# State space prelude: convolutions from PSUM on VectorE and ScalarE, dt's row spread by its own weights, z projected first, small weights loaded ahead

## The chip, the cores and the metric

The kernel runs on the eight cores of one Trainium2 chip. Each core has one block of 128 tokens of one of two sequences to deliver and computes everything that this block needs by itself; the cores exchange nothing. The time of a run is the device time of its slowest core in microseconds (us). The engines are named as in the profile: PE (TensorE matmul), PEld (its weight load), DVE (VectorE), ACT (ScalarE), POOL (GpSimd), SP (SyncE, which here only issues DMAs).

## The reference, cut to what matters

Four layers follow each other: attention, a second attention with a mixture of experts, a state space layer, and a second mixture of experts. The change lies in the state space layer, ahead of its scan:

```python
xn = x * jax.lax.rsqrt(jnp.mean(x * x, axis=-1, keepdims=True) + EPS) * norm_w
xz = jnp.einsum('bld,ed->ble', xn, in_proj_w)             # 256 -> 2 x 512
x_inner, z = jnp.split(xz, 2, axis=-1)
xc = conv1d(x_inner, conv_w, causal, 4 taps, one filter per channel) + conv_b
xc = _silu(xc)
x_ssm = jnp.einsum('bld,ed->ble', xc, x_proj_w)           # 512 -> 16 + 16 + 1
dt = jax.nn.softplus(x_ssm[..., -1:] * dt_w[:, 0] + dt_b)
B_p, C_p = x_ssm[..., :16], x_ssm[..., 16:32]
A = -jnp.exp(A_log)
h = exp(dt*A) * h + (dt*xc) * B_p                         # for every token, 512 x 16 states
y = sum(h * C_p) + D * xc
out = (y * _silu(z)) @ out_proj_w.T + residual
```

(The convolution and the scan are abridged to one line each.)

## The kernel before, in words

The program is a row of blocks, one per layer part, each with its own instruction list for every engine; a barrier of all engines stands between two blocks. Inside a block, engines wait on counting semaphores only (`wait_ge` on one side, `then_inc` on the other), and each engine takes its list in the order of the code. No scheduler moves anything: the order of the source is the order of the run. The state space block (lines 1250 to 1624) runs from 376.8 us to about 502 us of the profiled core. Its tokens are the 512 of the sequence (`S`), its 512 channels are four tiles `m` of 128 (`KI`), its 16 states are `n` (`NS`). PSUM has eight banks of 128 x 512 fp32.

The prelude, up to the first decay of the scan, goes like this.

- PE turns the normed tokens (`nrm`, line 173) into banks 0 and 1. ACT and DVE bring them to SBUF, scaled, and split them into a high and a low part, `xh` and `xl` (lines 179 to 196): one half on ACT, one on DVE, first the scaled value, then the high part, then the difference.
- PE multiplies by the input weights, three products for each (high-high, low-high, high-low) and two k-tiles, for the four tiles of x_inner, into banks 2 to 5 (lines 1272 to 1274, 24 matmuls of 512 columns).
- ACT copies each tile to `xin` in SBUF (line 1373). DVE convolves tiles 0 to 2 there, one `tensor_scalar` and three `scalar_tensor_tensor` each (lines 1480 and 1483). PE convolves tile 3 with four matmuls against diagonal matrices `dtap`, which DVE makes first (lines 1472 and 1281). ACT applies silu (lines 1377 and 1383) into `xc`.
- DVE, PE and ACT wait on one semaphore, `c_loaded`, for all eight weight transfers of the block, `sel` (1 MB) and `wout` (512 KB) among them; SP issues them when the block begins (lines 1253 to 1256).
- PE projects `xc` to the 33 rows of B, C and dt (line 1288), DVE masks them (line 1492), PE spreads dt's row over 128 partitions with a selecting matrix `sel_step` (line 1292) and turns the B and C rows (line 1294). Only then come z's 24 matmuls of 128 columns (lines 1303 to 1305).
- DVE forms the argument of softplus for each tile (line 1496, into `dt`); ACT takes Abs, Exp and Ln of it (lines 1390, 1396, 1399, into `du`); DVE adds (line 1516) and runs a backward sum over time into `reach` (line 1521). Beside that, DVE splits B and C into three bf16 parts (lines 1499 to 1508), POOL forms `du` = dt * xc (line 1579), PE turns it (line 1318) and ACT copies it back (line 1419).
- ACT copies the last block of dt (line 1440), loads the table of Exp and starts the 64 decays of the scan (line 1431). In the scan ACT makes the decays, the copies of B (line 1406) and the diagonals (line 1414), DVE multiplies, sums and scans (lines 1531 and 1540), POOL multiplies by B and C (lines 1588 and 1596), PE drives and sums (lines 1332 and 1355). After its last decay ACT applies silu to z (line 1454).

## Time and profile before

| what | value |
|---|---|
| median of 3 runs | 537.63 us |
| the three runs | 534.76, 557.3, 537.63 us |
| the profiled execution, its own time | 535.34 us |
| its span on the slowest core (core 0) | 533.4 us |
| spans of the eight cores | 521.5 to 533.4 us |
| busy on core 0 | PE 431.8, DVE 354.8, ACT 283.1, POOL 209.8 us |

The profile is one execution; 1.94 us of its time lie outside the span of core 0. Times in all rows are microseconds from the start of that core's span. A busy share over the whole span says little here, since every layer has another limit. Matmuls are pipelined: the time from the start of one to the start of the next is what it costs, and its duration has a tail of its own. An fp32 matmul shows as two records.

### The profile page before, as it was taken

The page shows a single profiled execution, that of the slowest core. Times are in us where ns is not written, and L with a number is a line of the kernel's source. Part 1 is how long each engine was busy: PE and PEld are TensorE (multiplying, and loading weights), DVE is VectorE, ACT ScalarE, POOL GpSimd, SP SyncE. Part 2 cuts the span into 40 slices and gives each one's busy share as a digit, 9 for nine tenths or more (in the row PEclk, how much of TensorE's full clock was granted, in tenths as well). Part 3 has the DMA queues.
Part 4 walks back from the last instruction along what each step waited for, and adds up shares of the span by engine and source line. Part 5 has one row for each costly group of instructions (what it writes and reads, how often), then busy time and mean ns, then how long its engine had stood idle before and what let it go on. Part 6 is the DMA issues. An engine that isn't in the chain of part 4 may idle for free. (4 is left out here: it accounts for less than half of the span.)

```text
span 533.4 us, 7747 instructions; the slowest of 8 cores (521.5 to 533.4 us)
## 1 busy us (share of the span) xinstructions
PE 431.8 (81%) x2544; PEld 317.9 (60%) x2544; DVE 354.8 (67%) x793; ACT 283.1 (53%) x690; POOL 209.8 (39%) x172
## 2 busy tenths in 40 slices
PE   3999998758889989889898997996575377776596
PEld 1565665636677767677677885785423365553354
DVE  0566566466969889898895305677466788886421
ACT  1657658213555666656655421323237799997221
POOL 1000000308676667765773001225000879896000
PEclk9989889978989999999998998589588589999599
DMA  7700000021431111021000000400495000000000
GB/s 188 209 2 2 1 2 1 1 59 62 116 103 60 32 49 41 21 79 41 1 1 2 1 1 0 159 0 2 108 300 202 0 2 0 2 1 0 1 0 11
DMA packets 16028, 24.81 MB, mean 47 GB/s; under 512 B 4431, under 2 KB 8531, under 8 KB 15732
## 3 DMA queue, kind: packets, MB, share of 16 engines
q1 hardware_dynamic: 15988, 24.32, 15.1%
q8 instruction: 21, 0.34, 0.3%
q14 instruction: 19, 0.16, 0.1%
HBM read 24.18 MB, written 0.13 MB: 46 GB/s over the span
## 5 line engine op out<-in xcount | busy, mean ns | idle before, releaser
L800 ACT ACTIVATE b_pr<-psum,b_nmax 128x128 f32<-128x128 f32 (+1 forms) x64 | 33.7, 527 | 55.8 <-DVE b_nmax L867 55.6
L901 POOL TENSOR_TENSOR b_qk<-b_part 128x512 f32<-128x512 f32 x32 | 43.2, 1354 | 40.1 <-DVE b_part L850 40.0
L1332 PEld LDWEIGHTS psum<-c_diag,c_duT 128*128 128x128 f32 x256 | 32.3, 204 | 31.0 <-ACT c_diag L1414 24.8
L1332 PE MATMUL psum<-c_diag,c_duT 128*128 128x128 f32 x256 | 35.2, 293 | 19.0 <-ACT c_diag L1414 13.6
L867 DVE TENSOR_REDUCE b_nmax<-psum 128x1 f32<-128x128 f32 (+1 forms) x64 | 31.3, 490 | 27.7 <-PE psum L666 26.5
L850 DVE SCALAR_TENSOR_TENSOR b_part<-psum,b_bqk,b_rope 64x512 f32<-64x512 f32 x64 | 48.0, 750 | 2.1
L875 DVE TENSOR_SCALAR b_pr<-b_pr,b_rsum 128x128 f32<-128x128 f32 (+1 forms) x64 | 47.7, 746 | 2.3
L909 POOL TENSOR_TENSOR b_qk_l<-b_qk,b_qk_h 128x512 fp32r<-128x512 f32 x32 | 41.1, 1297 | 15.4 <-ACT b_qk_h L785 11.8
L1588 POOL TENSOR_TENSOR c_dbu<-c_du,c_bs 128x512 f32<-128x512 f32 x32 | 40.3, 1279 | 7.1 <-ACT c_bs L1406 6.4
L635 PE MATMUL psum<-xh,b_wqk_h 128*128 128x512 f32 x64 | 29.0, 453 | 15.9 <-DVE b_part L850 11.4
L518 DVE TENSOR_REDUCE a_nmax<-psum 128x2 f32<-128x256 f32 (+3 forms) x32 | 26.3, 822 | 21.4 <-PE psum L345 21.0
L558 POOL TENSOR_TENSOR b_wqk_l<-b_wqk,b_wqk_h 128x512 fp32r<-128x512 f32 x2 | 2.5, 1264 | 96.3 <-ACT b_wqk_h L469 96.3
L458 ACT ACTIVATE a_pr<-psum,a_nmax 128x128 f32<-128x128 f32 (+3 forms) x64 | 33.1, 524 | 5.9 <-DVE a_nmax L518 5.4
L704 PE MATMUL psum<-b_wo,b_attT 128*128 128x256 f32 x128 | 30.7, 390 | 2.2 <-ACT b_attT L778 2.2
L354 PE MATMUL psum<-ident,a_pr 128*128 128x128 f32 x160 | 26.3, 299 | 4.6 <-DVE a_prT L525 4.5
L674 PE MATMUL psum<-ident,b_pr 128*128 128x128 f32 x160 | 28.6, 277 | 0.0
L663 PE MATMUL psum<-b_qk_h 128*128 128x128 f32 (+1 forms) x64 | 26.0, 407 | 2.9 <-POOL b_qk_l L909 2.9
L846 DVE SCALAR_TENSOR_TENSOR b_part<-psum,b_bqk,b_rope 128x512 f32<-128x512 f32 x32 | 23.8, 743 | 5.3 <-PE psum L637 5.0
L704 PEld LDWEIGHTS psum<-b_wo,b_attT 128*128 128x128 f32 x128 | 24.0, 195 | 5.2 <-issue 2.3
L637 PE MATMUL psum<-xl,b_wqk_h 128*128 128x512 f32 x64 | 26.4, 412 | 0.0
L636 PE MATMUL psum<-xh,b_wqk_l 128*128 128x512 f32 x64 | 26.3, 410 | 0.0
L155 POOL TENSOR_TENSOR rstd<-var_eps,power 128x2 f32<-128x2 f32 (+1 forms) x4 | 2.6, 651 | 59.8 <-DVE var_eps L120 59.8
(265 smaller groups left out, 1244.8 us busy)
## 6 DMA issues: line engine op xcount, KB each, us to landing
...
d_up<-in_d_wup SPq DMA_DIRECT2D x8, 512.0 KB, 11.6
...
```

Source lines behind the costliest of these rows:

```text
L458: act.activation(pr[s % 6][:, 0:w], sc_of(u, n)[:, 0:w], ACT.Exp, bias=nmax[:, s:s + 1], scale=1.0, accum_out=ssum[:, s:s + 1]).then_inc(s ...
L635: pe.matmul(x[:, :], wh, xh[:, kt, :], start=(kt == 0), stop=False)
L674: ins = pe.transpose(tp[s % 2][:, j * P:(j + 1) * P], pr[s % (LAG + 1)][:, j * P:(j + 1) * P], ident[:, :])
L704: ins = pe.matmul(op[t][:, 0:D], attT[:, h, t * P:(t + 1) * P], wo[:, h, :], start=(h == 0), stop=(h == B_H - 1))
L800: act.activation(pr[s % (LAG + 1)][:, 0:w], sc[s % 2][:, 0:w], ACT.Exp, bias=nmax[:, s:s + 1], scale=1.0, accum_out=ssum[:, s:s + 1]).then ...
L850: ins = v.scalar_tensor_tensor(out=t[lo:lo + half_p, 1, :], in0=xb_of(h, c)[hi:hi + half_p, :], scalar=bqk[lo:lo + half_p, c, 1, h:h + 1], ...
L867: v.tensor_reduce(nmax[:, s:s + 1], sc[s % 2][:, 0:w], AX.X, ALU.max, negate=True).then_inc(sem("b_max"), 1)
L875: v.tensor_scalar(p, p, rsum[:, s - 1:s], None, ALU.mult).then_inc(sem("b_pr"), 1)
L901: pool.tensor_tensor(qk[c][:, :], part[c][:, 0, :], part[c][:, 1, :], ALU.add).then_inc(sem("b_qk"), 1)
L909: pool.tensor_tensor(qk_l[h % 2][c][:, :], qk[c][:, :], qk_h[h % 2][c][:, :].bitcast(F32), ALU.subtract).then_inc(sem("b_qk_lo"), 1)
L1332: ins = pe.matmul(TURNED[r % 3][:, j * P:(j + 1) * P], duT[k][:, j * P:(j + 1) * P], diag[n % 2][:, j, :], start=True, stop=True)
L1588: pool.tensor_tensor(dbu[r % 4][:, :], du[:, m, :], bs[n % 2][:, :], ALU.mult).then_inc(sem("c_dbu"), 1)
```

## The change

It has six parts, all in the prelude.

1. The five small weight tensors (`c_cw`, `c_cols`, `c_alog`, `c_live`, `c_wx`) are loaded in the block before, behind its own loads, under a semaphore `c_small`. `sel` and `wout` stay, each under its own; `sel_step` is gone.
2. `xh` and `xl` are made straight from PSUM: ACT writes both high parts, DVE both low parts.
3. All four convolutions are made from PSUM: ACT writes the last tap with the bias into `xc`, DVE adds the other three taps in place with `scalar_tensor_tensor`. `xin`, `conv`, `dtap` and the PE convolution are gone. ACT applies silu in place.
4. PE projects z right behind x_inner, and ACT applies silu to it at once, from PSUM; the silu behind the scan is gone, with its table load.
5. dt's row is spread by a matmul of its own: its weight column, broadcast to 128 columns, against each tile of `xc`, next to the matmul for the 32 rows of B and C. So there are eight fp32 matmuls of 512 columns in place of four and one.
6. Abs and Exp alternate on ACT, and Ln writes into PSUM banks (`LOGS`: 6, 7, 0, 5), from which DVE adds. Since these banks are then in use longer, the last four C rows are spread later and two turns change banks.

```diff
--- before.py
+++ after.py
@@ -1010,6 +1015,9 @@
...
                     sp.dma_start(win[:, :, :], a["c_win"].rearrange("(k p) n -> p k n", p=P)).then_inc(sem("c_win"), 16)
+                    for dst, name in ((cw, "c_cw"), (cols, "c_cols"), (alog, "c_alog"), (live, "c_live")):
+                        sp.dma_start(dst[:], a[name]).then_inc(sem("c_small"), 16)
+                    sp.dma_start(wx[:, :, :], a["c_wx"].rearrange("(k p) n -> p k n", p=P)).then_inc(sem("c_small"), 16)
...
-                    for dst, name in ((cw, "c_cw"), (cols, "c_cols"), (alog, "c_alog"), (sel_step, "c_sel_step"),
-                                      (live, "c_live"), (sel, "c_sel")):
-                        sp.dma_start(dst[:], a[name]).then_inc(sem("c_loaded"), 16)
-                    sp.dma_start(wx[:, :, :], a["c_wx"].rearrange("(k p) n -> p k n", p=P)).then_inc(sem("c_loaded"), 16)
-                    sp.dma_start(wout[:, :, :], a["c_wout"].rearrange("(k p) n -> p k n", p=P)).then_inc(sem("c_loaded"), 16)
+                    sp.dma_start(sel[:, :, :], a["c_sel"]).then_inc(sem("c_sel"), 16)
+                    sp.dma_start(wout[:, :, :], a["c_wout"].rearrange("(k p) n -> p k n", p=P)).then_inc(sem("c_wout"), 16)
...
                         ins.then_inc(sem("c_in"), 1)
 
-                    pe.wait_ge(sem("c_dtap"), TAPS)
-                    pe.wait_ge(sem("c_zero"), 1)
-                    pe.wait_ge(sem("c_in_out"), KI)
-                    for k in range(TAPS):
-                        ins = pe.matmul(bank[7][:, :], dtap[:, k, :], xin[:, KI - 1, k:k + S],
-                                        start=(k == 0), stop=(k == TAPS - 1))
...
+                    pe.wait_ge(sem("c_small"), SSM_SMALL)
+                    for m in range(KI):
+                        pe.wait_ge(sem("c_xc"), m + 1)
+                        ins = pe.matmul(bank[7][:, :], wx[:, m, 2 * NS:ROWS].to_broadcast([P, P]), xc[:, m, :],
+                                        start=(m == 0), stop=(m == KI - 1))
+                        if m == KI - 1:
+                            ins.then_inc(sem("c_step"), 1)
+                        ins = pe.matmul(bank[0][0:2 * NS, :], wx[:, m, 0:2 * NS], xc[:, m, :], start=(m == 0), stop=(m == KI - 1))
+                    ins.then_inc(sem("c_bc"), 1)
+                    pe.wait_ge(sem("c_rows"), 1)
+                    for j in range(NT):
+                        ins = pe.transpose(bank[0][:, j * 2 * NS:(j + 1) * 2 * NS], bc[:, j * P:(j + 1) * P],
+                                           ident[0:2 * NS, 0:2 * NS])
+                    ins.then_inc(sem("c_b_turned"), 1)
...
+                    def spread_c(n):
+                        dst = cb[n // 4][:, n % 4 * P:(n % 4 + 1) * P]
+                        pe.matmul(dst, sel[:, NS + n, :], bcs[:, LAST], start=True, stop=True).then_inc(sem("c_cb"), 1)
+
+                    pe.wait_ge(sem("c_sel"), 16)
                     pe.wait_ge(sem("c_split"), 1)
                     spread_b(0)
-                    for n in range(NS):
-                        dst = cb[n // 4][:, n % 4 * P:(n % 4 + 1) * P]
-                        pe.matmul(dst, sel[:, NS + n, :], bcs[:, LAST], start=True, stop=True).then_inc(sem("c_cb"), 1)
+                    for n in range(NS - 4):
+                        spread_c(n)
+                    pe.wait_ge(sem("c_bs"), 1)
+                    turn_u(0, bank[1])
                     pe.wait_ge(sem("c_bT"), 1)
-                    turn_u(0, bank[0])
-                    pe.wait_ge(sem("c_bs"), 1)
-                    turn_u(1, bank[1])
...
-                    evac_act(act, 2, sem("c_turn"), rmsw)
-                    for m in range(KI):
+                    for k in range(KD):
+                        act.wait_ge(sem("c_turn"), k + 1)
+                        act.activation(xh[:, k, :], bank[k][:, :], ACT.Copy, scale=rmsw[:, k:k + 1]).then_inc(sem("c_hi"), 1)
+                    act.wait_ge(sem("c_small"), SSM_SMALL)
+
+                    def tap(m):
                         act.wait_ge(sem("c_in"), m + 1)
-                        act.activation(xin[:, m, TAPS - 1:], bank[2 + m][:, :], ACT.Copy).then_inc(sem("c_in_out"), 1)
+                        act.activation(xc[:, m, :], bank[2 + m][:, :], ACT.Identity, scale=cw[:, m, TAPS - 1:TAPS],
+                                       bias=cols[:, CB, m:m + 1]).then_inc(sem("c_tap"), 1)
 
                     def silu_conv(m):
                         act.wait_ge(sem("c_conv"), m + 1)
-                        act.activation(xc[:, m, :], conv[m % 2][:, :], ACT.Silu).then_inc(sem("c_xc"), 1)
-
+                        act.activation(xc[:, m, :], xc[:, m, :], ACT.Silu).then_inc(sem("c_xc"), 1)
+
+                    tap(0)
+                    tap(1)
+                    tap(2)
                     silu_conv(0)
+                    tap(3)
                     silu_conv(1)
-                    act.wait_ge(sem("c_loaded"), SSM_SMALL)
-                    act.wait_ge(sem("c_conv_pe"), 1)
-                    act.activation(xc[:, KI - 1, :], bank[7][:, :], ACT.Silu,
-                                   bias=cols[:, CB, KI - 1:KI]).then_inc(sem("c_xc"), 1)
+                    act.wait_ge(sem("c_z"), 1)
+                    act.activation(gz[:, :], bank[6][:, :], ACT.Silu).then_inc(sem("c_gz"), 1)
                     silu_conv(2)
+                    silu_conv(3)
                     act.activation(nega[:, :, :], alog[:, :, :], ACT.Exp).then_inc(sem("c_ea"), 1)
 
-                    for m in range(KI):
+                    def absolute(m):
                         act.wait_ge(sem("c_v"), m + 1)
                         act.activation(du[:, m, :], dt[:, m, :], ACT.Abs).then_inc(sem("c_abs"), 1)
+
+                    def exponential(m):
+                        act.wait_ge(sem("c_abs"), m + 1)
+                        act.activation(du[:, m, :], du[:, m, :], ACT.Exp, scale=-1.0).then_inc(sem("c_e"), 1)
+
+                    absolute(0)
+                    for m in range(KI):
+                        if m + 1 < KI:
+                            absolute(m + 1)
+                        exponential(m)
                     act.wait_ge(sem("c_b_turned"), 1)
                     act.activation(bT[:, :, :].rearrange("p t n -> p (t n)"), bank[0][:, 0:NT * 2 * NS],
                                    ACT.Copy).then_inc(sem("c_bT"), 1)
                     for m in range(KI):
-                        act.wait_ge(sem("c_abs"), m + 1)
-                        act.activation(du[:, m, :], du[:, m, :], ACT.Exp, scale=-1.0).then_inc(sem("c_e"), 1)
-                    for m in range(KI):
                         act.wait_ge(sem("c_e"), m + 1)
-                        act.activation(du[:, m, :], du[:, m, :], ACT.Ln, bias=1.0).then_inc(sem("c_l"), 1)
+                        if m == 0:
+                            act.wait_ge(sem("c_gz"), 1)
+                        if m == 2:
+                            act.wait_ge(sem("c_bT"), 1)
+                        act.activation(LOGS[m][:, :], du[:, m, :], ACT.Ln, bias=1.0).then_inc(sem("c_l"), 1)
...
+                            copy_u(m, bank[1 - m])
                     for q in range(STEPS):
                         n = q // KI
                         decay(q)
-                        if q == 1:
-                            for i in range(KI):
+                        if q in (1, 2):
+                            for i in range(KI - 1) if q == 1 else (KI - 1,):
                                 act.wait_ge(sem("c_cb"), 4 * i + 4)
                                 act.activation(cs[:, 4 * i * P:4 * (i + 1) * P], cb[i][:, :], ACT.Copy).then_inc(sem("c_cs"), 1)
...
-                    evac_dve(v, own, 2, sem("c_turn"), rmsw)
+                    for k in range(KD):
+                        v.wait_ge(sem("c_hi"), k + 1)
+                        v.scalar_tensor_tensor(out=xl[:, k, :], in0=bank[k][:, :], scalar=rmsw[:, k:k + 1],
+                                               in1=xh[:, k, :].bitcast(F32), op0=ALU.mult,
+                                               op1=ALU.subtract).then_inc(sem("x_lo"), 1)
...
-                        v.tensor_scalar(dtap[:, k, :], ident[:, :], cw[:, KI - 1, k:k + 1], None,
-                                        ALU.mult).then_inc(sem("c_dtap"), 1)
-                    v.wait_ge(sem("c_zero"), 1)
-                    for m in range(KI - 1):
-                        v.wait_ge(sem("c_in_out"), m + 1)
...
+                    for m in range(KI):
+                        v.wait_ge(sem("c_tap"), m + 1)
+                        for d in range(1, TAPS):
+                            if d > 1:
+                                own.sync()
+                            ins = v.scalar_tensor_tensor(out=xc[:, m, d:S], in0=bank[2 + m][:, 0:S - d],
+                                                         scalar=cw[:, m, TAPS - 1 - d:TAPS - d], in1=xc[:, m, d:S],
...
 
-                    v.wait_ge(sem("c_bc"), 1)
-                    v.wait_ge(sem("c_zero"), 3)
-                    v.tensor_tensor(bc[0:ROWS, :], bank[0][0:ROWS, :], live[:, :], ALU.mult).then_inc(sem("c_rows"), 1)
-                    v.wait_ge(sem("c_rows"), 1)
+                    v.wait_ge(sem("c_zero"), 1)
                     v.wait_ge(sem("c_step"), 1)
                     for m in range(KI):
+                        if m == KI - 1:
+                            v.wait_ge(sem("c_bc"), 1)
+                            v.tensor_tensor(bc[:, :], bank[0][0:2 * NS, :], live[0:2 * NS, :], ALU.mult).then_inc(sem("c_rows"), 1)
                         v.tensor_scalar(dt[:, m, :], bank[7][:, :], cols[:, DTW, m:m + 1], cols[:, DTB, m:m + 1],
                                         ALU.mult, ALU.add).then_inc(sem("c_v"), 1)
+                    v.wait_ge(sem("c_rows"), 1)
 
                     own.mark(v.tensor_copy(bcs[0:32, :], bc[0:32, :]))
                     own.sync()
...
-                        v.scalar_tensor_tensor(out=dt[:, m, :], in0=dt[:, m, :], scalar=0.0, in1=du[:, m, :],
+                        v.scalar_tensor_tensor(out=dt[:, m, :], in0=dt[:, m, :], scalar=0.0, in1=LOGS[m][:, :],
                                                op0=ALU.max, op1=ALU.add).then_inc(sem("c_dt"), 1)
                         v.wait_ge(sem("c_dt"), m + 1)
```

The rest of the diff moves tile allocations, the matching waits in the first drive steps of the scan (`c_cs`, `c_duT`), the copy of the fourth quarter of C on ACT behind the decay of step 2, the z matmuls (unchanged in form), and the wait for `wout` ahead of the output projection.

On PE, between the input projection and the turns of B and C, the rows before are these (`dtap` are the diagonal matrices, `wx` the weights of B, C and dt):

```order
L1274 MATMUL psum<-xl,c_win_h 128x512
L1281 MATMUL psum<-c_xin,c_dtap 128x512 [waits c_in_out,c_zero,c_dtap]
L1281 MATMUL psum<-c_xin,c_dtap 128x512 x3
L1288 MATMUL psum<-c_xc,c_wx 33x512 [waits c_xc,c_loaded]
L1288 MATMUL psum<-c_xc,c_wx 33x512 [waits c_xc] x3
L1292 MATMUL psum<-c_bc,c_sel_step 128x512 [waits c_zero,c_rows]
L1294 MATMUL psum<-ident,c_bc 128x32 x4
L1303 MATMUL psum<-xh,c_win_h 128x128
```

and now, from the last matmuls of z on:

```order
L1279 MATMUL psum<-xh,c_win_h 128x128
L1280 MATMUL psum<-xh,c_win_l 128x128
L1281 MATMUL psum<-xl,c_win_h 128x128
L1287 MATMUL psum<-c_xc,c_wx 128x512 [waits c_xc,c_small]
L1291 MATMUL psum<-c_xc,c_wx 32x512
L1287 MATMUL psum<-c_xc,c_wx 128x512 [waits c_xc]
L1291 MATMUL psum<-c_xc,c_wx 32x512
...
L1295 MATMUL psum<-ident,c_bc 128x32 [waits c_rows]
```

The convolution on PE is gone, z stands in its place, and the pair for dt and for B and C repeats four times, with no step through DVE between the rows and the spread.

On ACT, from the input projection to Ln, before (`c_v` counts the arguments of softplus):

```order
L1373 ACTIVATE c_xin<-psum 128x512 [waits c_in] x4
L1377 ACT_TABLE_LOAD
L1377 ACTIVATE c_xc<-c_conv 128x512 [waits c_conv] x2
L1383 ACTIVATE c_xc<-psum,c_cols 128x512 [waits c_conv_pe,c_loaded]
L1377 ACTIVATE c_xc<-c_conv 128x512 [waits c_conv]
L1386 ACT_TABLE_LOAD
L1386 ACTIVATE c_nega<-c_alog 128x64
L1390 ACTIVATE c_du<-c_dt 128x512 [waits c_v] x4
L1392 ACTIVATE c_bT<-psum 128x128 [waits c_b_turned]
L1396 ACTIVATE c_du<-c_du 128x512 [waits c_abs] x4
L1399 ACT_TABLE_LOAD
L1399 ACTIVATE c_du<-c_du 128x512 [waits c_e] x4
```

and now, from the second tap to the second Exp:

```order
L1379 ACTIVATE c_xc<-psum,c_cols,c_cw 128x512 [waits c_in] x2
L1384 ACT_TABLE_LOAD
L1384 ACTIVATE c_xc<-c_xc 128x512 [waits c_conv]
L1379 ACTIVATE c_xc<-psum,c_cols,c_cw 128x512 [waits c_in]
L1384 ACTIVATE c_xc<-c_xc 128x512 [waits c_conv]
L1393 ACTIVATE c_gz<-psum 128x512 [waits c_z]
L1384 ACTIVATE c_xc<-c_xc 128x512 [waits c_conv] x2
L1396 ACT_TABLE_LOAD
L1396 ACTIVATE c_nega<-c_alog 128x64
L1400 ACTIVATE c_du<-c_dt 128x512 [waits c_v] x2
L1404 ACTIVATE c_du<-c_du 128x512 [waits c_abs]
L1400 ACTIVATE c_du<-c_dt 128x512 [waits c_v]
```

The last tap stands behind the first silu, z's silu between the second and the third, and Abs runs one tile ahead of Exp. The number of table loads up to the scan is the same.

## Rows read from the trace of the kernel before

**Rows 1.** Spans of the cores and their mean granted TensorE clock

```profile
core 0: 533.4 us, clock 0.906
core 7: 530.8 us, clock 0.912
```

**Rows 2.** Busy time of core 0 in the scan: us, then each engine, clock, DMA

```profile
422.06:488.00 65.94, 48.33 (x290) 35.78 (x290) 54.26 (x186) 65.94 (x143) 57.86 (x47) 0.94 0.00 1
```

**Rows 3.** Timeline, PE: start us, us, line, operation [idle before <- releaser]

```profile
381.39 0.77 PE L1272 MATMUL psum<-xh,c_win_h 128*128 128x512 f32 x1 [2.64 <-DVE xl L196]
...
385.23 0.40 PE L1272 MATMUL psum<-xh,c_win_h 128*128 128x512 f32 x1
...
388.49 0.40 PE L1274 MATMUL psum<-xl,c_win_h 128*128 128x512 f32 x1
391.82 5.40 PE L1281 MATMUL psum<-c_xin,c_dtap 128*128 128x512 f32 x8 [2.93 <-DVE c_dtap L1472]
402.76 1.12 PE L1292 MATMUL psum<-c_bc,c_sel_step 128*128 128x512 f32 x2 [0.78 <-DVE c_bc L1492]
404.18 0.33 PE L1303 MATMUL psum<-xh,c_win_h 128*128 128x128 f32 x1
...
406.80 0.28 PE L1305 MATMUL psum<-xl,c_win_h 128*128 128x128 f32 x1
```

**Rows 4.** Timeline of DVE on core 0, first part

```profile
390.89 0.87 DVE L1472 TENSOR_SCALAR c_dtap<-ident,c_cw 128x128 f32<-128x128 f32 x4 [8.59 <-DMA c_wout<-in_c_wout]
...
392.25 2.33 DVE L1483 SCALAR_TENSOR_TENSOR c_conv<-c_xin,c_cw,c_conv 128x512 f32<-128x512 f32 x3
...
404.00 2.96 DVE L1496 TENSOR_SCALAR c_dt<-psum,c_cols 128x512 f32<-128x512 f32 x4 [1.29 <-PE psum L1292]
```

**Rows 5.** Timeline of ACT on core 0

```profile
378.57 0.69 ACT L179 ACTIVATE scratch<-psum,rmsw 128x512 f32<-128x512 f32 x1 [4.22 <-PE psum L173]
...
404.84 2.78 ACT L1390 ACTIVATE c_du<-c_dt 128x512 f32<-128x512 f32 x4 [2.39 <-DVE c_dt L1496]
...
407.69 2.18 ACT L1396 ACTIVATE c_du<-c_du 128x512 f32<-128x512 f32 x4
409.88 1.28 ACT L1399 ACT_TABLE_LOAD   x1
411.18 2.19 ACT L1399 ACTIVATE c_du<-c_du 128x512 f32<-128x512 f32 x4
...
422.06 0.72 ACT L1431 ACTIVATE c_decays<-c_reach,c_nega 128x512 f32<-128x512 f32 x1
```

**Rows 6.** A window of core 0, columns as in rows 2

```profile
391.80:395.00 3.20, 3.18 (x4) 1.48 (x5) 3.09 (x5) 0.39 (x1) 0.00 (x0) 0.51 1.03 357
```

**Rows 7.** PE on core 1: the same eight records as L1281 in rows 3

```profile
386.39 3.67 PE L1281 MATMUL psum<-c_xin,c_dtap 128*128 128x512 f32 x8 [0.78 <-ACT c_xin L1373]
```

**Rows 8.** Timeline of DVE and POOL on core 0, softplus and backward sums

```profile
411.92 0.69 DVE L1516 SCALAR_TENSOR_TENSOR c_dt<-c_dt,c_du 128x512 f32<-128x512 f32 x1 [1.17 <-ACT c_du L1399]
412.69 1.97 POOL L1579 TENSOR_TENSOR c_du<-c_dt,c_xc 128x512 f32<-128x512 f32 x1 [35.06 <-DVE c_dt L1516]
413.52 1.69 DVE L1516 SCALAR_TENSOR_TENSOR c_dt<-c_dt,c_du 128x512 f32<-128x512 f32 x1
...
420.44 1.90 DVE L1521 TENSOR_TENSOR_SCAN c_reach<-c_dt 128x383 f32<-128x383 f32 x1
```

**Rows 9.** Timeline in the scan: one POOL instruction and DVE beside it

```profile
432.30 1.28 POOL L1596 TENSOR_TENSOR c_hc<-c_hs,c_cs 128x512 f32<-128x512 f32 x1
432.55 0.54 DVE L1531 SCALAR_TENSOR_TENSOR psum<-psum,c_dbu 128x384 f32<-128x384 f32 x1
```

**Rows 10.** Line 846: durations in ns, min/median/max, first and last start us

```profile
L846 DVE SCALAR_TENSOR_TENSOR b_part<-psum,b_bqk,b_rope x32: 736/739/753, 117.7 to 281.1; 128x512 f32<-128x512 f32 x32
```

**Rows 11.** Timeline of ACT at the second router

```profile
503.39 1.28 ACT L1678 ACT_TABLE_LOAD   x1 [13.46 <-PEq L1249]
505.04 0.21 ACT L1678 ACTIVATE probs<-probs 128x8 f32<-128x8 f32 x1 [0.37 <-DVE probs L960]
```

68 lines of the change are left out of this document (22 added, 46 removed).

## The prediction

> **What bounds the kernel now.** I first read the spans of the cores. The slowest is core 0, its span 2.6 us longer than that of core 7 [rows 1], so the sum is made on core 0. Then I looked at the stretch behind the edit, the scan: from the first decay at 422.06 to the end of the last at 488.0 ACT is busy for all 65.94 us of 65.94, DVE for only 54.26 [rows 2]. ACT's instructions in it stay the same in number and size (the fourth copy of C only moves by one step). So the scan is a block of fixed length that begins when the first decay begins, and the whole change is worth what it moves that start. Busy shares over the span do not tell that; the timelines of PE, DVE and ACT ahead of 422.06 are, read backwards from it.
>
> The prelude is a relay with one runner at a time. PE waits 2.64 us for the low part of the tokens and starts the projection at 381.39 [rows 3]. DVE then stands for 8.59 us until 390.89, and what ends that wait is the DMA of `wout`, the last of eight transfers under one semaphore [rows 4]. From there come diagonals, three convolutions of 0.54 + 2.33 us, the projection, the mask, the spread of dt's row at 402.76 [rows 3], and the softplus argument at 404.00 [rows 4]. ACT's Abs, Exp, a table load and Ln follow [rows 5], then additions and backward sums on DVE that take turns with POOL [rows 8], then 1.3 us for the table of Exp, then the decay [rows 5].
>
> **The change, part by part.** Times are those of the old timeline, so that the shift can be read.
>
> *Split of the tokens.* ACT writes the first high part in 0.69 us from 378.57 [rows 5], the second beside DVE's first low part. DVE's two low parts read PSUM; the nearest row is 0.74 us each [rows 10]. 378.57 + 0.69 + 2 x 0.74 + 0.1 of hand-over is 380.85: **0.5 us** earlier. If ACT's second half were late by a whole instruction, this is 0; more than 0.8 it cannot be.
>
> *PE up to dt's row.* The projection keeps its pace: nine matmuls at half clock in 3.84 us, then 0.233 us each [rows 3]; 7.3 us, so 388.2. z's 24 matmuls cost 2.62/23 = 0.114 us each [rows 3], 2.7 us: 390.9. Now the fp32 matmuls. At full clock eight records took 3.67 us, 0.17 of it tail [rows 7], so 0.44 a record and 0.88 a matmul. dt's row is complete with the seventh of eight: 390.9 + 7 x 0.88 + 0.17 = 397.2, and DVE starts at 397.3 instead of 404.00. PE is the limit only if `xc` is there in time. The last tap pass of DVE starts when ACT has written tap 0, about 384.5; twelve passes at 2.33/3 = 0.78 [rows 4] end at 393.8, silu at 394.5. PE wants that tile at 390.9 + 6 x 0.88 = 396.2, so 1.7 us of slack cover the convolutions; without it each further 0.1 us per pass would cost 1.2. Together **6.7 us** (the 0.5 included). The wait for the DMA, the diagonals, the PE convolution (5.40) and the mask between rows and spread are gone from the path; three more fp32 matmuls and z are on it.
>
> *Loads.* Five issues of SP go into the block before, behind all of its own, and nothing is queued behind them there. `sel`, now first in its block, is wanted only at about 403.7. Before, everything up to `wout` had landed by 390.89. Nothing, with 13 us of cover.
>
> *Softplus on ACT.* Four Abs took 2.78 us, paced by DVE, four Exp 2.18 [rows 5], 0.55 each. Alternating, ACT does not wait for DVE; the mask for B and C (0.7) now stands ahead of the fourth argument, which is ready at 400.8, just when ACT comes to it. I take 0.4 off the 7.92 us between 404.00 and 411.92: the first addition comes at 404.8, **7.1 us** earlier. Ends: 0 and 0.6. Splitting B and C ends near 403.9, still ahead.
>
> *Additions, backward sums and the port.* The first addition took 0.69, alone; the next 1.69, beside a POOL multiplication that itself took 1.97 [rows 8] against 1.28 in the scan [rows 9]. Each waits out the other: 1.69 = 0.69 + 1.0. In the scan a DVE instruction with one input in PSUM and one in SBUF runs in 0.54 beside POOL [rows 9], with no wait. The new addition is of that kind, so it no longer waits; the backward sum, with two SBUF reads, still does. The last one took 1.90 [rows 8], its own 0.95 and the rest of one POOL instruction, so DVE comes next after one. Counted from the first addition: it ends at 0.7, sum 0 at 1.6, POOL's first product at 2.7, addition 1 at 2.3, sum 1 (after POOL) at 3.6, POOL's second at 4.8, addition 2 at 4.3, sum 2 at 5.6, addition 3 at 6.4. That was 8.5. Now the turn of POOL's second product is nearly as late: 4.9 + 1.1 on PE, 0.6 + 0.5 on ACT for copies, then the table load of 1.3: first decay at 8.4 against 422.06 - 411.92 = 10.14. **1.75 us**. If the addition waits as before: 0. If nothing waited for anything, PE's turn and ACT's copies still stand: 2.6.
>
> *What is new to wait for.* The second turn waits for three additions (its bank holds a logarithm), at 4.3 done before POOL's 4.8: nothing. The last four C rows come behind the first drive, 0.5 us of PE, while ACT still loads its table. Ln into PSUM: ACT's decays write both, 0.61 us apart either way: nothing.
>
> *Silu of z and its table load behind the scan.* They ran beside DVE and PE; nobody waited. The load ahead of the router's Exp also goes. It took 1.28 us from 503.39, and Exp then still waited 0.37 us for DVE [rows 11], so I count nothing. The Trainium skill (ScalarE: Activation LUTs, What ACT_TABLE_LOAD costs) puts every switch at about 2.66 us, a drain of 1.38 behind the load of 1.28. By that Exp could not have started before 506.05, and dropping the load would win another 1.0, so the sum would be 525.5. The trace does not agree: Exp started at 505.04, and Ln 0.02 us after its load [rows 5].
>
> The Trainium skill (VectorE: DVE Perf Modes, the section on the TRN2 errata) also has a rule against this change: a VectorE instruction that reads PSUM costs 62 cycles at 0.96 GHz more than one from SBUF, 0.065 us. On the path that would be four additions, 0.26 us, and a sum of 526.7; the twelve taps, 0.8, would stay under PE's slack. The rows show 0.739 from PSUM [rows 10] and 0.78 from start to start from SBUF [rows 4], so I take no surcharge.
>
> **The sum.** 7.1 + 1.75 = 8.85 us off the profiled execution's own 535.34 gives **526.5 us**. That execution lies 2.3 us under the median shown, 537.63, which has one run of 557.3 in it; the other two straddle it.
>
> **The rivals.**
> - *The port blocks the addition as before.* PSUM as one input then helps nothing, and the last term is 0: 535.34 - 7.1 = 528.2. Rows 9 speak against it, though no row has this very addition beside POOL.
> - *Slower than before: PE's clock stays at its lower level.* New work is all on PE. At half clock the 15 later projection matmuls cost 0.43 instead of 0.233, 2.9 more; z's up to double, 2.7; seven fp32 matmuls 0.85 to 0.88 more each, 6.0. 11.6 against 8.85 won: 538.1. It decides once more than three quarters of this stretch run slow. For it: PE's clock was 0.51 in 391.8 to 395, behind an idle stretch of 2.93 us [rows 6, 3]. Against it: that idle stretch is what the change fills, and the projection rose to full speed at 385.23 and stayed there [rows 3].
> - *DVE is the limit, not PE.* With 1.0 us a tap pass from PSUM, the last silu ends at 397.2 and dt's row at 398.3: 527.6. Nothing shows such a pass.
> - *Core 0's lead does not come back.* It was 2.6 us behind the next core [rows 1] before this change plays any part. If that is chance of one execution, the slowest core gains it too: 523.9, over 2% below the profiled time. Cores 0 and 7 stand at the same DMA wait, so the change itself will not spread them.
>
> **Chances.** My forecast 0.60; the port 0.12; the clock 0.06; DVE the limit 0.05; core 0's lag gone, or several terms at their better ends, 0.17. The bounds of the terms give 525.2 (0.2 and 0.85 better) to 529. The range takes in the port, DVE and the lag, with about 1.5 us for how executions differ: 522.5 to 531.5, which leaves out most of the clock's case and something on both sides, 0.2 in all. Two per cent, about what a measurement of this kernel tells from no change, are 10.7 us; the forecast's 8.85 (1.7%) stays inside, and so do the port, DVE and the clock's 538.1. Over 2% faster is the last case, and a little of the first: 0.20. Slower by over 2% would need some 20 us more than forecast: 0.03. Within: 0.77.
>
> **What would show it.** Right: DVE's first softplus argument 16.4 us after PE starts the projection (22.6 now), with PE gapless and its clock at 1.0 between; the additions at about 0.7 us with only the sums stretched; the first decay 32.3 us after that start (40.7); ACT full through a scan of 66 us; Exp of the router no earlier against DVE. Wrong: a gap on PE ahead of an `xc` tile, additions of 1.7 us, a PE clock near 0.5 after 386, idle time on ACT inside the scan, or DVE waiting on `sel`.

## The result and the profile after

| what | before | after |
|---|---|---|
| median of 4 runs each | 536.19 us | 528.38 us |
| lowest and highest | 532.02 and 557.3 us | 528.02 and 528.74 us |
| the profiled execution, its own time | 535.34 us | 528.74 us |
| its slowest core, span | core 0, 533.4 us | core 2, 526.7 us |

The ratio is 0.9879, with a 95% interval of 0.9855 to 0.9904: 1.2% faster, inside the 2% that count as no change here. The ratio leaves out the slow run of 557.3 us, so it is not the quotient of the two medians. The forecast was 526.5 us, in a range of 522.5 to 531.5; the measured 528.38 is in the range and 1.9 us above the forecast.

Spans of the cores after, against [rows 1]:

```profile
core 0: 518.4 us, clock 0.924
...
core 2: 526.7 us, clock 0.909
...
core 7: 525.9 us, clock 0.912
```

Core 0, the slowest before, is now the third fastest. So before and after are laid side by side in segments, each from one row's start to another's: turns of the tokens on PE, projection on PE, DVE's first softplus argument, DVE's first addition, ACT's first decay, the end of its last, the end of the span.

| segment, us | before, core 0 | after, core 2 | forecast |
|---|---|---|---|
| from the span's start to the turns | 376.80 | 378.00 | 376.80 |
| turns to projection | 4.59 | 4.04 | 4.1 |
| projection to first argument | 22.61 | 17.43 | 16.4 |
| to the first addition | 7.92 | 7.49 | 7.5 |
| to the first decay | 10.14 | 8.18 | 8.4 |
| the scan | 65.94 | 65.94 | 65.94 |
| to the end of the span | 45.4 | 45.6 | 45.4 |

The relay up to the first decay is 8.1 us shorter. The slowest core began it 1.2 us later, and its tail is 0.2 longer: 6.7 us of span, 6.6 of time.

PE of core 2 after, in a timeline (start us, us, engine and line, operation, then the idle time before it and what ended that), against [rows 3]:

```profile
378.00 1.94 PE L173 MATMUL psum<-ident,scratch 128*128 128x128 f32 x8 [8.29 <-PEq L1012]
382.04 0.77 PE L1270 MATMUL psum<-xh,c_win_h 128*128 128x512 f32 x1 [2.10 <-DVE xl L1480]
...
386.02 0.44 PE L1270 MATMUL psum<-xh,c_win_h 128*128 128x512 f32 x1
...
389.56 0.22 PE L1279 MATMUL psum<-xh,c_win_h 128*128 128x128 f32 x1
...
392.19 1.07 PE L1287 MATMUL psum<-c_xc,c_wx 128*128 128x512 f32 x2
393.19 1.04 PE L1291 MATMUL psum<-c_xc,c_wx 128*32 128x512 f32 x2
394.17 1.12 PE L1287 MATMUL psum<-c_xc,c_wx 128*128 128x512 f32 x2
395.22 1.04 PE L1291 MATMUL psum<-c_xc,c_wx 128*32 128x512 f32 x2
...
398.23 1.12 PE L1287 MATMUL psum<-c_xc,c_wx 128*128 128x512 f32 x2
399.28 1.05 PE L1291 MATMUL psum<-c_xc,c_wx 128*32 128x512 f32 x2
```

From 382.04 to dt's row, no row of PE has an idle time in it. The projection takes 7.52 us (7.3 forecast), z 2.63 (2.7), the seven fp32 matmuls up to dt's row 7.09, from 392.19 to 399.28, where 6.2 were forecast. They start 1.00, 0.98, 1.05 us apart, not 0.88.

DVE and POOL of core 2, against [rows 4] and [rows 8]:

```profile
385.86 8.99 DVE L1498 SCALAR_TENSOR_TENSOR c_xc<-psum,c_cw,c_xc 128x511 f32<-128x511 f32 x12 [2.90 <-ACT c_xc L1379]
399.47 2.25 DVE L1512 TENSOR_SCALAR c_dt<-psum,c_cols 128x512 f32<-128x512 f32 x3 [4.62 <-PE psum L1287]
...
406.96 0.69 DVE L1531 SCALAR_TENSOR_TENSOR c_dt<-c_dt,psum 128x512 f32<-128x512 f32 x1 [0.74 <-ACT psum L1420]
407.68 0.96 DVE L1536 TENSOR_TENSOR_SCAN c_reach<-c_dt 128x383 f32<-128x383 f32 x1
408.55 0.66 DVE L1531 SCALAR_TENSOR_TENSOR c_dt<-c_dt,psum 128x512 f32<-128x512 f32 x1
409.24 1.26 DVE L1536 TENSOR_TENSOR_SCAN c_reach<-c_dt 128x383 f32<-128x383 f32 x1
```

```profile
407.72 5.73 POOL L1592 TENSOR_TENSOR c_du<-c_dt,c_xc 128x512 f32<-128x512 f32 x3 [29.41 <-DVE c_dt L1531]
```

The wait for the DMA of `wout`, 8.59 us in [rows 4], is gone. Twelve tap passes run in 8.99 us, 0.75 each, and then DVE waits 4.62 us for PE: PE is the limit. The second addition, 1.69 us in [rows 8], takes 0.66 beside a busy POOL; the sum behind it takes 1.26 where the first takes 0.96.

Two windows of core 2 (length, busy time of PE, PEld, DVE, ACT, POOL, then PE's granted clock, the DMA share and GB/s), against [rows 2] and [rows 6]:

```profile
415.14:481.08 65.94, 48.94 (x286) 36.35 (x290) 53.97 (x185) 65.94 (x143) 58.01 (x48) 0.94 0.00 1
386.20:400.30 14.10, 14.10 (x56) 6.99 (x54) 9.20 (x14) 7.95 (x11) 0.00 (x0) 1.00 1.00 366
```

ACT fills the scan as before, 65.94 of 65.94. PE is busy for 14.10 of 14.10 us at a clock of 1.00, its level of 2.4 GHz.

### The profile page after: what moved, and what is told of

Its sections match the earlier page's. It is cut to its first block and busy times, and to the rows that moved or that the text cites. A ratio compares the mean times of both kernels' runs of the same rounds, so it can differ in the third digit from the quotient of the medians.

```text
span 526.7 us, 7725 instructions; the slowest of 8 cores (517.5 to 526.7 us)
## 1 busy us (share of the span) xinstructions
PE 430.5 (82%) x2536; PEld 317.7 (60%) x2542; DVE 349.7 (66%) x786; ACT 280.8 (53%) x688; POOL 208.8 (40%) x170
## 5 line engine op out<-in xcount | busy, mean ns | idle before, releaser
L1325 PE MATMUL psum<-c_diag,c_duT 128*128 128x128 f32 x256 | 36.0, 298 | 16.7 <-ACT c_diag L1435 13.5
L523 DVE TENSOR_REDUCE a_nmax<-psum 128x2 f32<-128x256 f32 (+3 forms) x32 | 26.3, 822 | 22.3 <-PE psum L350 21.8
L359 PE MATMUL psum<-ident,a_pr 128*128 128x128 f32 x160 | 25.2, 289 | 4.4 <-DVE a_prT L530 4.3
```

Of the source, the lines that this page charges most:

```text
L1325: ins = pe.matmul(TURNED[r % 3][:, j * P:(j + 1) * P], duT[k][:, j * P:(j + 1) * P], diag[n % 2][:, j, :], start=True, stop=True)
```

## Experiments

Theory A: the segment up to the first argument fell because the small weights no longer wait behind `sel` and `wout`; the additions fell because a logarithm in PSUM keeps DVE out of POOL's way; PE then sets the pace, with fp32 matmuls that cost 1.0 us. Rivals stand with each run. The two chips of these runs granted some pairs of cores a clock of about 0.83 in every kernel, the kernel before included, so segments are compared on the cores that had full clock in the segment, and said apart for the others.

### Only the loads

The kernel before, with the six small transfers (`sel_step` among them) in the block ahead and `sel` and `wout` each under its own semaphore:

```diff
+                    for dst, name in ((cw, "c_cw"), (cols, "c_cols"), (alog, "c_alog"), (sel_step, "c_sel_step"), (live, "c_live")):
+                        sp.dma_start(dst[:], a[name]).then_inc(sem("c_small"), 16)
+                    sp.dma_start(wx[:, :, :], a["c_wx"].rearrange("(k p) n -> p k n", p=P)).then_inc(sem("c_small"), 16)
...
```

> The kernel before with one part of the change alone: the small weights (and sel_step) are loaded in the block ahead, and sel and wout have semaphores of their own. Theory A (the shared semaphore was most of the gain): from PE's projection to DVE's first softplus argument every core takes about 17.4 us, as in the changed kernel (17.2 to 17.5), where it took 21.9 to 22.6 on cores 0, 2, 4, 7 and 18.0 to 18.9 on the others; worked out from the rows of before: the PE convolution begins when ACT has copied the fourth tile, 8.1 us after the projection began, then 3.5, four projections of 0.9, mask 0.7, spread 1.1. The other segments stay (turns to projection 4.59, argument to first addition 7.92, to first decay 10.14), so it keeps 5.2 us of the 8.1 on the cores that waited longest, and lies some 3 us above the changed kernel. Theory B (the PSUM convolutions and dt's own spread are what shortened this segment): with the loads ahead it still takes 20 us or more, and the time is within 2 us of before.

Measured: projection to first argument 17.1 to 17.5 us on cores 2 to 7, and 20.7 and 20.6 on cores 0 and 1, which had a clock of 0.82. The other segments up to the end of the scan as before (4.59, 7.92, 10.15, 65.95). DVE of core 4, in a timeline:

```profile
379.18 0.87 DVE L1474 TENSOR_SCALAR c_dtap<-ident,c_cw 128x128 f32<-128x128 f32 x4
381.99 0.55 DVE L1482 TENSOR_SCALAR c_conv<-c_xin,c_cw,c_cols 128x512 f32<-128x512 f32 x1 [1.94 <-ACT c_xin L1375]
...
395.86 0.81 DVE L1498 TENSOR_SCALAR c_dt<-psum,c_cols 128x512 f32<-128x512 f32 x1 [1.29 <-PE psum L1292]
```

The diagonals now come before the first tile is there; DVE waits for ACT, not for a DMA. This one edit takes the segment to the changed kernel's own 17.2 to 17.5. Beside it, the convolutions from PSUM, z's place and dt's own matmuls add nothing in this segment at full clock. At the lower clock they do: the changed kernel, in its later runs below, takes 19.4 to 19.6 us there, against 20.6 and 20.7 here. The whole run, though, came to 0.996 of before (0.991 to 1.002), so the next question was whether the long wait is there in every execution.

### The kernel before once more

> The kernel before, unedited, profiled on the chip of the other runs. Question: in its first profile four cores took 21.9 to 22.6 us from projection to the first softplus argument, the other four 18.0 to 18.9, by how late the last of eight transfers landed. Loads ahead took that segment to 17.1 to 17.5, and yet the whole run came to 0.996 of before. Theory 1: the long wait is there in every execution; three to five cores show 21 us or more here too, and loads ahead won 4 to 5 us on them that another core then hid. Theory 2: the long wait was a feature of one execution; here most cores show 17.5 to 19, and the loads were worth 1 us or less.

Measured: 22.4, 20.6, 21.7, 18.4, 18.5, 22.1, 22.1 and 20.0 us on cores 0 to 7; cores 0 and 1 had a clock of 0.83. DVE, on cores 0 and 5:

```profile
391.23 0.87 DVE L1472 TENSOR_SCALAR c_dtap<-ident,c_cw 128x128 f32<-128x128 f32 x4 [7.94 <-DMA c_wout<-in_c_wout]
...
385.83 0.87 DVE L1472 TENSOR_SCALAR c_dtap<-ident,c_cw 128x128 f32<-128x128 f32 x4 [8.04 <-DMA c_wout<-in_c_wout]
```

Theory 1 stands: the wait belongs to the kernel, on about half of the cores. The gain of the loads depends on the core: 4 to 5 us on a late core at full clock (21.7 to 22.6 less 17.1 to 17.5), about 1 on an early one, and between them on core 7. At the lower clock it is 22.4 and 20.6 against 20.7 and 20.6, so 0 to 1.7, since PE's own work there takes nearly as long as the wait. In the profiled execution of the loads alone those two cores ended last (536.0 and 536.7 us, the others 523.3 to 532.8), and the gain of the others did not show in the run.

### Is the block ahead needed, or only the semaphore?

The kernel before; the small transfers stay in the block, but first and in a semaphore of their own:

```diff
-                                      (live, "c_live"), (sel, "c_sel")):
+                                      (live, "c_live")):
                         sp.dma_start(dst[:], a[name]).then_inc(sem("c_loaded"), 16)
                     sp.dma_start(wx[:, :, :], a["c_wx"].rearrange("(k p) n -> p k n", p=P)).then_inc(sem("c_loaded"), 16)
+                    sp.dma_start(sel[:, :, :], a["c_sel"]).then_inc(sem("m_wdn0"), 16)
+                    sp.dma_start(wout[:, :, :], a["c_wout"].rearrange("(k p) n -> p k n", p=P)).then_inc(sem("m_wdn1"), 16)
...
```

> The kernel before, with one edit: the six small weight transfers are issued first and have the shared semaphore to themselves, sel and wout follow under one each. All stay in the block; nothing is loaded ahead. Theory A: what cost 4 to 5 us on four cores was the wait for the 1.5 MB of sel and wout under a shared semaphore; the small ones land by about 382, DVE has its diagonals before the first xin tile, and projection to first softplus argument is 17.1 to 17.6 us on all cores (22.6 and 18.8 before), as when they were loaded a block ahead. Theory B: the block's start is itself too late, since 16 engines share the experts' weights behind them; then 18 to 20 us and DVE still idle on a DMA.

Measured: 17.1 to 17.4 us on the six cores at full clock, 20.7 on cores 0 and 1 at 0.82. DVE of core 4:

```profile
380.31 0.88 DVE L1475 TENSOR_SCALAR c_dtap<-ident,c_cw 128x128 f32<-128x128 f32 x4 [0.48 <-DMA c_wx<-in_c_wx]
382.55 0.55 DVE L1483 TENSOR_SCALAR c_conv<-c_xin,c_cw,c_cols 128x512 f32<-128x512 f32 x1 [1.37 <-ACT c_xin L1376]
```

Theory A, to the letter: `wx` ends a wait of 0.48 us, 1.4 us before DVE has work. The wait was one for 1.5 MB that nobody needed yet. Its runs, 538.4 to 541.9 us, lay with those of before (536.2 to 543.3), the low-clock cores 0 and 1 ending last in the profiled one: a segment that is 5 us shorter on other cores doesn't show.

### The change without its loads

```diff
+                    for dst, name in ((cw, "c_cw"), (cols, "c_cols"), (alog, "c_alog"), (live, "c_live"), (sel, "c_sel")):
+                        sp.dma_start(dst[:], a[name]).then_inc(sem("c_small"), 16)
+                    sp.dma_start(wx[:, :, :], a["c_wx"].rearrange("(k p) n -> p k n", p=P)).then_inc(sem("c_small"), 16)
+                    sp.dma_start(wout[:, :, :], a["c_wout"].rearrange("(k p) n -> p k n", p=P)).then_inc(sem("c_small"), 16)
...
```

> The changed kernel with its loads undone: the small weights are loaded in the block again, and they, sel and wout (seven transfers; sel_step no longer exists) share one semaphore, on which ACT's first tap waits. Theory A: convolutions from PSUM cannot start before the last transfer, so a late landing hits the path whole. With the landing 9.5 us after the projection's start, as on core 0 before, tap 0.7, twelve passes 9, silu 0.6 and one pair of matmuls 1 give 21 us from projection to first argument; with a landing 5 us after it, the 17.4 of PE's own limit. Theory B: the new order hides the transfers anyway, 17.2 to 17.5 on every core. The rest as in the changed kernel: 4.04, 7.5, 8.19.

Measured: 22.6, 22.3, 22.9 and 22.6 us on cores 1, 2, 5 and 7, and 18.2, 17.5, 17.5 and 17.3 on the others. Three timelines of core 7, of ACT, DVE and PE, and a window:

```profile
394.08 2.12 ACT L1378 ACTIVATE c_xc<-psum,c_cols,c_cw 128x512 f32<-128x512 f32 x3 [9.67 <-DMA c_wout<-in_c_wout]
```

```profile
394.89 8.99 DVE L1497 SCALAR_TENSOR_TENSOR c_xc<-psum,c_cw,c_xc 128x511 f32<-128x511 f32 x12 [8.56 <-ACT c_xc L1378]
407.98 2.25 DVE L1511 TENSOR_SCALAR c_dt<-psum,c_cols 128x512 f32<-128x512 f32 x3 [4.10 <-PE psum L1286]
```

```profile
398.29 2.05 PE L1286 MATMUL psum<-c_xc,c_wx 128*128 128x512 f32 x2 [2.49 <-ACT c_xc L1383]
400.26 1.92 PE L1290 MATMUL psum<-c_xc,c_wx 128*32 128x512 f32 x2
402.11 1.70 PE L1286 MATMUL psum<-c_xc,c_wx 128*128 128x512 f32 x2
```

```profile
398.29:402.11 3.82, 3.82 (x4) 0.65 (x5) 3.71 (x6) 2.06 (x4) 0.00 (x0) 0.50 1.01 350
```

Theory A. With a late landing the new order is no better in this segment than the old one. And 22.3 to 22.9 is 1.3 to 1.9 above the 21 expected: PE stood for 2.49 us until the first tile came, and behind that gap its granted clock was 0.50, so that its first matmuls started 1.97 and 1.85 us apart and DVE waited 4.10 us for the row, where the 21 took the convolutions for the limit. The prediction's rival of PE's clock is real on these four cores; in the changed kernel itself the early loads keep it away. The four runs, 536.4 to 556.9 us, had cores down to a clock of 0.77, and say nothing of the kernel's time. The two kernels before and the two after make a square: on a late core 21.7 to 22.6 before and 22.3 to 22.9 in the new order, with loads ahead 17.1 to 17.5 and 17.2 to 17.5.

### The logarithm in SBUF again

```diff
-                        act.activation(LOGS[m][:, :], du[:, m, :], ACT.Ln, bias=1.0).then_inc(sem("c_l"), 1)
+                        act.activation(du[:, m, :], du[:, m, :], ACT.Ln, bias=1.0).then_inc(sem("c_l"), 1)
...
-                        v.scalar_tensor_tensor(out=dt[:, m, :], in0=dt[:, m, :], scalar=0.0, in1=LOGS[m][:, :],
+                        v.scalar_tensor_tensor(out=dt[:, m, :], in0=dt[:, m, :], scalar=0.0, in1=du[:, m, :],
```

> The changed kernel with Ln writing to SBUF again and the addition reading both inputs there; all waits as they are. Port theory: the first addition takes 0.7 us, the others 1.7 behind POOL, first addition to first decay 10.1 us as in the kernel before, against 8.19 now; the time rises by 1.9 us. Rival (the wait was for ACT or for the order of the sums, not for POOL's access to SBUF): additions stay at 0.66 us and the segment at 8.2.

Measured: first addition to first decay 10.14 to 10.15 us on every core, the segments ahead of it as in the changed kernel at like clock; ratio to before 0.994 (0.989 to 0.999). DVE of core 3:

```profile
409.86 0.69 DVE L1531 SCALAR_TENSOR_TENSOR c_dt<-c_dt,c_du 128x512 f32<-128x512 f32 x1 [0.76 <-ACT c_du L1420]
410.58 0.95 DVE L1536 TENSOR_TENSOR_SCAN c_reach<-c_dt 128x383 f32<-128x383 f32 x1
411.46 1.69 DVE L1531 SCALAR_TENSOR_TENSOR c_dt<-c_dt,c_du 128x512 f32<-128x512 f32 x1
```

The same instruction with its second input in SBUF takes 1.69 us again, against 0.66: the operand's place is worth the whole 1.95 us. The Trainium skill (SBUF — State Buffer, SBUF: two separate sides) says that a VectorE instruction with two SBUF inputs and a GpSimd one that reads SBUF hold a shared port pair in turn; the trace agrees, 1.69 with two SBUF inputs, 0.66 with one.

### Fewer z matmuls: does the clock need them?

```diff
...
-                            pe.matmul(dst, wh, xh[:, kt, LAST], start=(kt == 0), stop=False)
-                            pe.matmul(dst, wl, xh[:, kt, LAST], start=False, stop=False)
-                            ins = pe.matmul(dst, wh, xl[:, kt, LAST], start=False, stop=(kt == KD - 1))
+                        ins = pe.matmul(bank[6][:, m * P:(m + 1) * P], win_h[:, 0, DI + m * P:DI + (m + 1) * P], xh[:, 0, LAST],
+                                        start=True, stop=True)
```

> The changed kernel with z's projection cut from 24 matmuls to 4 (only the high-high product of the first k-tile is computed, so z is not the reference's). It takes away what fills PE between the projection and the first tile of xc. If PE's clock stays at its upper level over the gap of about 1.1 us, the fp32 matmuls start with the first tile of xc, at 9.0 us instead of 10.15 after the projection began, and the first argument comes 1.1 us earlier; the time falls by 1.1. If the clock falls in the gap, as it did before behind an idle stretch of 2.93 us, matmuls cost 1.7 us and the argument comes up to 5 us later.

Measured: projection to first argument 16.2 to 16.6 us on the six cores at full clock. PE of core 4, a timeline and two windows:

```profile
388.12 0.56 PE L1276 MATMUL psum<-xh,c_win_h 128*128 128x128 f32 x4
389.79 1.09 PE L1283 MATMUL psum<-c_xc,c_wx 128*128 128x512 f32 x2 [1.11 <-ACT c_xc L1380]
390.82 1.04 PE L1287 MATMUL psum<-c_xc,c_wx 128*32 128x512 f32 x2
391.79 1.12 PE L1283 MATMUL psum<-c_xc,c_wx 128*128 128x512 f32 x2
```

```profile
388.00:389.79 1.79, 0.68 (x6) 0.52 (x5) 1.72 (x4) 1.78 (x3) 0.00 (x0) 1.00 1.06 319
389.79:397.90 8.11, 8.11 (x16) 1.71 (x16) 4.28 (x7) 4.22 (x7) 0.00 (x0) 1.00 1.00 325
```

PE waits 1.11 us for ACT and keeps its clock of 1.00; the matmuls stay 1.0 us apart. Twenty matmuls of 0.11 us less, 2.2 us, shorten the segment by 1.0; the rest of z filled a wait for the first tile. A gap of this length does not set off the clock rival; the gaps of 1.96 to 3.58 us with the loads back did. The ratio to before is 0.989, as that of the changed kernel.

### Why 1.0 us a matmul

The changed kernel, with both matmuls of a pair on 128 broadcast weight columns:

```diff
-                        ins = pe.matmul(bank[0][0:2 * NS, :], wx[:, m, 0:2 * NS], xc[:, m, :], start=(m == 0), stop=(m == KI - 1))
+                        ins = pe.matmul(bank[0][:, :], wx[:, m, 2 * NS:ROWS].to_broadcast([P, P]), xc[:, m, :],
+                                        start=(m == 0), stop=(m == KI - 1))
```

> The changed kernel with the B and C matmul of each tile given the same 128 broadcast weight columns as the dt matmul, still into bank 0 and in alternation with bank 7 (so B and C are not computed; their rows hold dt's row). It asks why eight alternating fp32 matmuls start 1.0 us apart and four of one kind 0.88. Theory W (the change between 128 and 32 weight columns costs 0.12): starts 0.88 apart, projection to first argument 16.6 in place of 17.45. Theory K (the change of bank, or of the accumulation, costs it): still 1.0 and 17.4.

Measured: projection to first argument 16.2 to 16.7 us on seven cores (17.4 on core 5), and on core 1:

```profile
392.65 1.02 PE L1287 MATMUL psum<-c_xc,c_wx 128*128 128x512 f32 x2
393.51 1.02 PE L1291 MATMUL psum<-c_xc,c_wx 128*128 128x512 f32 x2
394.37 1.02 PE L1287 MATMUL psum<-c_xc,c_wx 128*128 128x512 f32 x2
```

They start 0.86 apart, with the banks still alternating: theory W. The weight loads (PEld) show where the rest was, first in this kernel, then in the changed one on core 2:

```profile
392.23 0.19 PEld L1287 LDWEIGHTS psum<-c_xc,c_wx 128*128 128x128 f32 x1 [0.24 <-ACT c_xc L1385]
392.65 0.19 PEld L1287 LDWEIGHTS psum<-c_xc,c_wx 128*128 128x128 f32 x1 [0.24 <-issue]
```

```profile
393.19 0.14 PEld L1291 LDWEIGHTS psum<-c_xc,c_wx 128*32 128x32 f32 x2 [0.76 <-issue]
394.17 0.30 PEld L1287 LDWEIGHTS psum<-c_xc,c_wx 128*128 128x128 f32 x2 [0.84 <-ACT c_xc L1384]
```

With one width, the load for the matmul at 392.65 already runs at 392.23, beside the matmul before it. With two widths, each matmul's first load (it has two, one for each of its records) starts only with the matmul itself (393.19, 394.17). A load takes 0.19 for 128 columns and 0.11 for 32 (0.11 in the rows of the next experiment), and 0.86 + 0.19 = 1.05, 0.86 + 0.11 = 0.97: the two distances seen. That the load can't run ahead when the width changes fits both numbers; why it can't, no run shows. The Trainium skill (TensorE: Matmul & The Clock Gate, LDWEIGHTS (loading the stationary operand)) puts a load at columns / 1.2 ns, which gives estimates of 27 ns for 32 and 107 for 128; the records here are longer, 0.11 and 0.19 us, and the measurement decides.

### The four dt matmuls first

The changed kernel, with the weights of one width together and the mask behind the fourth argument:

```diff
-                        if m == KI - 1:
-                            ins.then_inc(sem("c_step"), 1)
+                    ins.then_inc(sem("c_step"), 1)
+                    for m in range(KI):
                         ins = pe.matmul(bank[0][0:2 * NS, :], wx[:, m, 0:2 * NS], xc[:, m, :], start=(m == 0), stop=(m == KI - 1))
...
```

> The changed kernel with the eight fp32 matmuls in another order: the four for dt's row first, then the four for B and C, and the mask on DVE behind the fourth softplus argument. Theory: PE's order decides when dt's row is complete. With four matmuls in one bank the row follows the last tile of xc, 13.5 us after the projection began, by 1.0: first argument at 14.6 us instead of 17.4, the rest of the chain unchanged (7.49, 8.19), so 2.8 us less in time. If alternating two banks and two weight widths is what made a matmul cost 1.0 instead of 0.88 us, the starts are now 0.88 apart; if the broadcast weights are, dt's four stay at 1.0 and B and C's fall to 0.88. Rival: the split of B and C into bf16 parts is now late and takes the place of the wait (first addition held by it, gain below 1 us).

Measured: projection to first argument 14.75 us on the cores at full clock, 15.2 to 15.3 on the others; then 7.5 and 8.19 (8.16 and 8.19 at the lower clock, where the split of B and C ends late). Core 2, whose span was 518.3 us, PE:

```profile
386.50 2.79 PE L1287 MATMUL psum<-c_xc,c_wx 128*128 128x512 f32 x6
389.87 1.13 PE L1287 MATMUL psum<-c_xc,c_wx 128*128 128x512 f32 x2 [0.58 <-ACT c_xc L1384]
390.92 3.62 PE L1291 MATMUL psum<-c_xc,c_wx 128*32 128x512 f32 x8
```

and its weight loads:

```profile
391.38 0.11 PEld L1291 LDWEIGHTS psum<-c_xc,c_wx 128*32 128x32 f32 x1 [0.32 <-issue]
```

Three dt matmuls run without a break, and the fourth now waits 0.58 us for ACT: at full clock the convolutions are the limit. The relay is 2.7 us shorter than in the changed kernel. Was the run, too? Its ratio to before was 0.988 (0.983 to 0.993), no better than the changed kernel's, but it had no changed kernel beside it on the same chip, so the two ran together twice more, on two chips.

> The changed kernel once more, unedited, on one chip with the next one, so that the two are compared directly. Segments on cores at full clock as in its first profile: turns of the tokens to projection 4.04 us, projection to the first softplus argument 17.2 to 17.5, to the first addition 7.5, to the first decay 8.19. If the first comparison (0.988) was chance of one chip, the ratio to the kernel before is 1.0 here.

> The changed kernel with the four dt matmuls ahead of the four for B and C, a second time, now beside the unedited changed kernel. Theory: the path is a relay, so 2.7 us off the segment from projection to the first softplus argument (14.75 in place of 17.45) come off the whole: ratio to the kernel before lower by 0.005 than that of the unedited one, about 525.7 where that has 528.4. Rival: the slowest core is set elsewhere (start of the stage, waits of other layers), and the two kernels time alike within 0.002.

> The changed kernel, unedited, for a direct comparison with the next one. 4.04, 17.2 to 17.5, 7.5, 8.19 us for the segments on cores at full clock, ratio to before 0.984 to 0.988.

> The changed kernel with its four dt matmuls ahead of the four for B and C, against the one before in this list. Spans of all cores so far, compared at like granted clock (0.90 to 0.94), give it 2.5 us less than the changed kernel, as its segment does; two medians of runs showed none of it. If the relay decides, its median is 2 to 3 us below that of the unedited kernel here, and spans at like clock repeat the 2.5 us. If something outside the stage sets the slowest core, both medians agree within 1 us again.

Measured: ratios to the kernel before of 0.984 (0.980 to 0.988) and 0.985 (0.980 to 0.990) in the first pair, 0.9882 (0.9849 to 0.9916) and 0.9879 (0.9842 to 0.9916) in the second. At full clock the segments repeated, 17.2 to 17.6 against 14.75. On the cores of lower clock it was 19.4 to 19.6 against 15.2 to 15.3, less 0.67 for the later first addition, so 3.5 us. Yet the ratios show none of it, and the medians of all runs (530.5 and 531.4 us, then 535.7 and 533.0) point both ways. The runs differ in one thing besides the kernel: in how many of them a core fell under a mean clock of 0.85. Split by that, the mean times of the runs that enter the ratios, both chips together (without three of them, two of before and one of dt first, in which a core fell under 0.82):

| lowest clock of any core | before | loads ahead | changed | dt first |
|---|---|---|---|---|
| 0.85 or more | 537.4 us (13 runs) | 533.7 (3) | 530.8 (6) | 527.8 (3) |
| 0.82 to 0.85 | 538.9 (24) | 536.4 (2) | 533.3 (3) | 531.4 (13) |

Within a row, dt first is 3.0 and 2.0 us below the changed kernel (standard errors 1.3 and 1.4), near what its segment says. On the first chip alone it is 2.5 (three runs against four) and 0.9 (ten against one). But the changed kernel had six of nine such runs in the upper row, dt first three of sixteen. Whether that is chance or whether the denser work draws the clock down, these runs don't tell. (The step from loads ahead to the changed kernel, 2.9 and 3.1 us with an error of about 2, fits that of the segments at full clock: 0.55 + 0.43 + 1.95.) So dt first is a shorter relay on every core, and its gain in run time is likely but not shown.

## Why the forecast came out as it did

*What bounds the kernel, and the scan as a fixed block.* Right: 65.94 us before and after, ACT full.

*Split of the tokens, 0.5.* 0.55 (4.59 to 4.04).

*PE up to dt's row, 6.2 without the split.* The relay's limit was named rightly, PE without a gap and at clock 1.00, but the segment from projection to argument fell by 5.18 us, not 6.2. The step that failed is the term "0.88 a matmul": it was read off eight records of one weight shape [rows 7] and put on a row of matmuls that alternates between 128 and 32 weight columns. Those cost 1.05 and 0.98, and seven of them 7.09 us in place of 7 x 0.88 = 6.16, 0.9 us of the miss of 1.0; the projection, 7.52 for 7.3, is the other part, and z (2.63 for 2.7) gives a little back. The nearest row was near in size and type, but not in what stands before it.

*Loads, "nothing".* That `sel`'s wait was covered is right. But the wait that went was credited to the convolutions, the PE convolution and the diagonals together; at full clock the experiments put the whole segment's gain on the loads. Nor was the PE convolution (5.40) on core 0's path: it ended at 397.2, while DVE's own convolutions ran to 400.2, and PE then stood for the last silu. With them alone, the old order reaches 17.1 to 17.5 us. The new order costs as much in fp32 matmuls and z as it saves, until dt goes first (14.75).

*The 1.7 us of slack over the convolutions.* The fourth silu ended at 394.88 + 0.63 = 395.5 and PE wanted the tile at 398.23: 2.7 us of slack, since PE came later than forecast. The DVE rival, 1.0 us a pass, fell: 0.75 from PSUM, against 0.78 from SBUF [rows 4].

*Softplus, 0.4.* 0.43.

*Additions and port, 1.75.* 1.96; the port rival (0) fell, with 1.95 us lost when the logarithm goes back to SBUF.

*PE's clock.* The rival to the other side fell for this kernel: 1.00 throughout, as no gap stood ahead of the fp32 matmuls. It was still 1.00 behind gaps of 1.11 us (z cut short) and 1.64 us (the kernel before once more, core 2). Before, it was 0.51 behind one of 2.93 us [rows 3, 6], and with the loads back 0.50 behind one of 2.49. So it is the early loads, and not z alone, that hold it off.

*Router's table load, nothing.* Exp came 16.37 us after the scan's end where it had been 17.04, but DVE released it in both, and the tail did not get shorter (45.4 and 45.6).

*Core 0's lag.* It was neither gone nor a property of core 0: the slowest core of the profile after entered the stage at 378.00, where core 0 had entered at 376.80. Over all profiles the cores enter between 368.6 and 382.2 (two cores of one profile at 393.2 and 397.2), in another order each time; what sets it no run here shows. As far as the profiles tell, its 1.2 us is chance. This 1.2, the tail's 0.2 and the missing 0.7 of the relay (8.12 for 8.85) make 2.15 of the 2.24 us between the forecast and the profiled time (526.5 and 528.74); the other 0.1 lies outside the spans.

*The bounds.* The two terms named, 0.2 and 0.85, give 525.45; the 525.2 needs the 0.3 that the split was allowed as well. The range does not change by it.
